# Two-layer Perceiver on one core: the experts over half of the tokens at a time, with the second attention's first steps among them

### What does this kernel compute?

```python
x = x + L0_xattn(ctx, ctx, layernorm(x), ...)      # softmax attention, 16 heads of 8, 1601 keys
x = x + L0_attn(layernorm(x), ...)                 # linear attention with cumulative sums
x = x + L0_ffn(layernorm(x), ...)                  # 8 experts, the best two of each token
x = x + L1_xattn(layernorm(x), ctx, ctx, mask, ...)# softmax attention again, other weights
x = x + L1_attn(layernorm(x), ...)
x = x + L1_ffn(layernorm(x), ...)

def _L0_ffn_ref(x, Wg, bg, W1, b1, W2, b2):        # E = 8, F = 128, H = 512
    gate_probs = jax.nn.softmax(x @ Wg + bg, axis=-1)
    _, top_idx = jax.lax.top_k(gate_probs, 2)
    selected = gate_probs * one_hot(top_idx).sum(-2)
    selected = selected / (selected.sum(-1, keepdims=True) + 1e-08)
    h = jax.nn.gelu(jnp.einsum('bsf,efh->bseh', x, W1) + b1)
    expert_out = jnp.einsum('bseh,ehf->bsef', h, W2) + b2[None, None]
    return jnp.einsum('bsef,bse->bsf', expert_out, selected)

def attention(q_in, ctx):                          # both cross attentions
    q, k, v = heads(q_in @ Wq + bq), heads(ctx @ Wk + bk), heads(ctx @ Wv + bv)
    return concat(softmax(q @ k.T / sqrt(8)) @ v) @ Wo + bo
```

### What does the change do?

Three things. First, the experts run in 16 steps: all eight over the first 512 tokens, then all eight over the other 512. Each expert's weights are loaded twice. Their buffers are now in `v_sb[1]`, `o_raw` and `probs` and no longer in `arena`. Second, between these steps stand, for the second attention, the keys (steps 2, 3), values (4 to 6) and all 32 maxima (12 to 15) of batch 0, the keys of batch 1 (7 to 10), and layer norm and query of the first half of the tokens (8, 9); those of the second half move into the loop of the first two batches. Third, at the start of the program ScalarE's queue issues the loads of the key and query weights, the constants of `dve_constants` are made after the queries' parts, keys are made in another order around the first half's queries, and the second half's compact queries are loaded later. The maxima taken ahead of their batch rise by three a batch up to ten instead of by ten in batch 0.

```diff
+        def begun(b):
+
+            return min(EARLY, 3 * b.number) if 0 <= b.number < B - 1 else 0
+
         def ahead_of_row(b):
 
-            return EARLY - 1 if 1 <= b.number < B - 1 else 0
+            return max(begun(b) - 1, 0)
 
         def slot(b, u):
 
...
-            start = b.number == 0
-            units = (2 * k, 2 * k + 1) if start and k < EARLY else (EARLY + k,)
+            first, more = begun(b), max(begun(b + 1) - begun(b), 0)
+            units = (first + 2 * k, first + 2 * k + 1) if k < more else (first + more + k,)
...
-        PROJ = [(w_k[0][:, :], a["wk0"]), (b_k[0][:, :], a["bk0"].rearrange("(c o) -> c o", o=1)),
-                (w_v[0][:, :], a["wv0"]), (w_q[0][:, :], a["wq0"]), (b_q[0][:, 0:1], a["bq0"].rearrange("(c o) -> c o", o=1)),
-                (b_v[0][:, :], a["bv0"].rearrange("(c o) -> c o", o=1)),
+        KEY_QUERY = [(w_k[0][:, :], a["wk0"]), (b_k[0][:, :], a["bk0"].rearrange("(c o) -> c o", o=1)),
+                     (w_q[0][:, :], a["wq0"]), (b_q[0][:, 0:1], a["bq0"].rearrange("(c o) -> c o", o=1))]
+        PROJ = [(w_v[0][:, :], a["wv0"]), (b_v[0][:, :], a["bv0"].rearrange("(c o) -> c o", o=1)),
...
+        def compact(e, g):
+
+            half = slice(NTOK // 2 * g, NTOK // 2 * g + NTOK // 2)
+            for slot, part in enumerate(Q_SLOT):
+                e.dma_start(q_compact[slot:QROWS:SLOTS, :, half], q_parts[:, part, half]).then_inc(d_qc[g], 16)
+
+        def act_compact(ac):
+            ac.wait_ge(s_qs, 3)
+            compact(ac, 0)
+
         def sp_xattn(sp, L):
             b0 = Bt(L, 0, 0)
-            sp.wait_ge(s_xnT, 2 * LN_OF[f"x{L}"] + 1)
-            chunk = NCH if L else 0
-            for g, ahead in ((0, NCH if L else 1), (1, NCH)):
-                for j in range(chunk, ahead):
+            if L == 0:
+                sp.wait_ge(s_xnT, 2 * LN_OF["x0"] + 1)
+                for j in range(NCH):
                     sp_stack(sp, b0, j)
-                chunk = ahead
-                sp.wait_ge(s_qs, 2 * L + g + 1)
-                half = slice(NTOK // 2 * g, NTOK // 2 * g + NTOK // 2)
-                for slot, part in enumerate(Q_SLOT):
-                    sp.dma_start(q_compact[slot:QROWS:SLOTS, :, half], q_parts[:, part, half]).then_inc(d_qc[g], 16)
-            for j in range(NCH):
-                sp_ctx(sp, b0 + 2, j)
-            for j in range(NCH):
-                sp_stack(sp, b0 + 1, j)
...
+        def xn_of(n, t):
+
+            return xn_late[:, t - 4, :] if n == LN_OF["x1"] and t >= 4 else xn[:, t, :]
...
         def pe_xattn(pe, L):
             b0, after = Bt(L, 0, 0), AFTER[L]
-            pe_keys_ahead(pe, b0, range(NCH if L else 1, NCH))
-            pe.wait_ge(s_qf, 2 * L + 2)
-            pe_keys_ahead(pe, b0 + 1, range(2))
-            for j in range(NCH):
-                wait(pe, s_V, nth(4, b0, j - 2))
-                pe_V(pe, b0, j, PVB + j % 2)
-            for u in range(UNITS):
-                pe_max(pe, b0, u, banks=AHEAD_BANKS)
-                if u in (PAIRS // 2, PAIRS + PAIRS // 2):
-                    pe_K_ahead(pe, b0 + 1, 2 + u // PAIRS)
-            pe_mrow(pe, b0)
+            if L == 0:
+                pe.wait_ge(s_qf, 2)
+                pe_keys_ahead(pe, b0 + 1, range(2))
+                for j in range(NCH):
+                    wait(pe, s_V, nth(4, b0, j - 2))
+                    pe_V(pe, b0, j, PVB + j % 2)
+                for u in range(UNITS):
+                    pe_max(pe, b0, u, banks=AHEAD_BANKS)
+                    if u in (PAIRS // 2, PAIRS + PAIRS // 2):
+                        pe_K_ahead(pe, b0 + 1, 2 + u // PAIRS)
+                pe.wait_ge(s_const, 6)
...
-            act_keys_ahead(ac, b0, range(NCH if L else 1, NCH))
-            act_keys_ahead(ac, b0 + 1, range(1))
-            for j in range(NCH):
-                act_V(ac, b0, j, PVB + j % 2)
-            act_keys_ahead(ac, b0 + 1, range(1, NCH))
+            if L == 0:
+                act_keys_ahead(ac, b0 + 1, range(1))
+                for j in range(NCH):
...
+        def dve_qparts(v, L, g):
+            half = slice(NTOK // 2 * g, NTOK // 2 * g + NTOK // 2)
+            v.wait_ge(s_qf, 2 * L + g + 1)
+            v_link(v, nc.vector.tensor_copy(q_parts[:, 0, half], q_full[:, half]))
+            v_link(v, nc.vector.tensor_tensor(q_rest[:, half], q_full[:, half], q_parts[:, 0, half], ALU.subtract))
+            v_link(v, nc.vector.tensor_copy(q_parts[:, 1, half], q_rest[:, half]))
+            nc.vector.tensor_tensor(q_parts[:, 2, half], q_rest[:, half], q_parts[:, 1, half], ALU.subtract).then_inc(s_qs, 1)
+
+        def dve_constants(v):
+            nc.vector.tensor_copy(ident_bf[:, :], ident).then_inc(s_const, 1)
+            v_link(v, nc.vector.tensor_copy(own_wide[QROWS:SROWS, :, :], own_pair.unsqueeze(2).broadcast_to([MROWS, PAIRS, 2 * S])))
+            v.wait_ge(d_proj, 16 * len(PROJ))
+            dve_wkr(v, 0)
+
...
-            for g in range(2):
-                half = slice(NTOK // 2 * g, NTOK // 2 * g + NTOK // 2)
-                v.wait_ge(s_qf, 2 * L + g + 1)
-                v_link(v, nc.vector.tensor_copy(q_parts[:, 0, half], q_full[:, half]))
-                v_link(v, nc.vector.tensor_tensor(q_rest[:, half], q_full[:, half], q_parts[:, 0, half], ALU.subtract))
-                v_link(v, nc.vector.tensor_copy(q_parts[:, 1, half], q_rest[:, half]))
-                nc.vector.tensor_tensor(q_parts[:, 2, half], q_rest[:, half], q_parts[:, 1, half], ALU.subtract).then_inc(s_qs, 1)
-            for u in range(UNITS):
-                dve_red(v, b0, u, banks=AHEAD_BANKS)
-            dve_mpart(v, b0)
-            dve_mrow(v, b0)
-            dve_bias(v, LN_OF[f"x{L}"], b_o[L])
+            if L == 0:
+                dve_qparts(v, 0, 0)
+                dve_normed(v, 0, 1)
+                dve_qparts(v, 0, 1)
+                dve_constants(v)
+                for u in range(UNITS):
+                    dve_red(v, b0, u, banks=AHEAD_BANKS)
+                dve_mpart(v, b0)
+                dve_mrow(v, b0)
+            else:
+                dve_stats(v, 1)
+                dve_normed(v, LN_OF["x1"], 1)
 
             def pair(b2, first, last):
                 for b in (b2, b2 + 1):
                     for k in range(UNITS):
-                        if k == UNITS - EARLY and (b + 1).exists():
-                            dve_mpart(v, b + 1)
                         if k == UNITS - 1:
                             if (b + 1).exists():
                                 dve_mrow(v, b + 1)
                             if not first:
                                 (dve_x if b.off else dve_norm)(v, b2 - 2)
+                            elif b.off:
+                                dve_bias(v, LN_OF[f"x{L}"], b_o[L])
+                        if k == 16 and first and b.off and L:
+                            dve_qparts(v, 1, 1)
                         for n, u in units_at(b, k):
                             dve_red(v, n, u)
+                            if u == UNITS - 1:
+                                dve_mpart(v, n)
...
-        w_1 = [carve(HALF + 512 * n, HID) for n in range(2)]
-        w_2 = [carve(HALF + 1024 + 512 * n, HID).rearrange("h (c f) -> h c f", c=HC) for n in range(2)]
-        hT = [carve(HALF + 2048 + 2048 * n, 2048).rearrange("h (c n) -> h c n", c=HC) for n in range(2)]
+        free_v = v_sb[1][:, :, :, :].rearrange("k t p e -> k (t p e)")
+        w_1 = [free_v[:, 512 * n:512 * n + HID] for n in range(2)]
+        w_2 = [free_v[:, 1024:1024 + HID].rearrange("h (c f) -> h c f", c=HC), o_raw[:, :, :]]
+        hT = [probs[:, 2 * n + 1:2 * n + 3, :].rearrange("h a n -> h (a n)").rearrange("h (c n) -> h c n", c=HC) for n in range(2)]
 
...
+            for s in range(STEPS):
+                e, n = s % E_, s % 2
+                if s == 0:
+                    sp.wait_ge(g_arena, 1)
+                wait(sp, m_w, s - 1)
+                sp.dma_start(w_1[n], at(flat1, e * (D * HID), D * HID).rearrange("(c h) -> c h", h=HID)).then_inc(d_w1[n], 16)
+                wait(sp, m_dn, s - 1)
+                sp.dma_start(w_2[n], at(flat2, e * (D * HID), D * HID).rearrange("(h c f) -> h c f", h=128, c=HC)).then_inc(d_exp[n], 16)
+                sp.dma_start(b_1[n][:, :], at(flatb, e * HID, HID).rearrange("(h c) -> h c", c=HC)).then_inc(d_exp[n], 16)
+                if 4 <= s < 4 + NCH:
+
                     sp.wait_ge(g_b2, 1)
+                    sp_stack(sp, Bt(1, 0, 0), s - 4)
+                if 12 <= s < 12 + NCH:
+                    sp_stack(sp, Bt(1, 0, 1), s - 12)
+                if s == 9:
                     for j in range(NCH):
-                        sp_stack(sp, Bt(1, 0, 0), j)
-            experts(pair)
+                        sp_ctx(sp, Bt(1, 0, 2), j)
...
+            def up(s):
+                half, n = s // E_, s % 2
+                pe.wait_ge(m_w, s + 1)
+                if s % E_ == 0:
                     pe.wait_ge(m_x, half + 1)
...
+                    if s >= MAX_FROM:
```

(200 more changed lines are left out.)

200 lines of the change are left out of this document (63 added, 137 removed).

### What does the profiler show before the change?

The page is one execution under the profiler, slowest core; times in us unless marked ns, Lnnn a source line. Parts: engine busy times, 40 slices in busy tenths (PEclk is TensorE's granted clock), DMA queues, the critical chain, the costliest instruction groups (busy, mean ns, idle before and its releaser), DMA issues.

```text
span 1201.9 us, 34226 instructions
## 1 busy us (share of the span) xinstructions
PE 1057.1 (88%) x14146; PEld 804.9 (67%) x14146; DVE 849.4 (71%) x1765; ACT 785.9 (65%) x1166; POOL 644.6 (54%) x568
## 2 busy tenths in 40 slices
PE   4699999999999996879898899999999999994644
PEld 1267777777777773448796377777777777774523
DVE  6778888888888836473114788888888888827577
ACT  2368887888878775243343378878888788674645
POOL 5947777677776601123210967777777777401400
PEclk9689999999999998579899699999999999996776
DMA  4735455554554440011310545554455544300000
GB/s 138 181 97 138 124 140 140 132 131 124 144 137 131 104 110 1 2 45 34 102 45 20 143 109 133 143 138 130 123 133 140 140 128 126 84 3 0 1 1 18
DMA packets 143339, 117.63 MB, mean 98 GB/s; under 512 B 47560, under 2 KB 128592, under 8 KB 143184
## 3 DMA queue, kind: packets, MB, share of 16 engines
q1 hardware_dynamic: 143184, 115.44, 36.7%
HBM read 33.02 MB, written 0.52 MB: 28 GB/s over the span
## 4 chain that ended last, share of the span: by engine, by line
PE 65%; DVE 24%; ACT 4%; issue 4%; POOL 2%; DMA 1%; SPq 1%; ACTq 0%; POOLq 0%; DVEq 0%
PE ps L437 14%; PE ps L452 13%; PE ps L464 12%; DVE row_max L757 9%; PE ps L418 6%; PE ps L412 5%; PE ps L1248 4%; PE ps L1236 3%; DVE max_parts L767 2%; DVE q_cur L774 1%; PE ps L479 1%; ACT probs L675 1%; PE ps L401 1%; PE ps L372 1%; DVE max_parts L765 1%
## 5 line engine op out<-in xcount | busy, mean ns | idle before, releaser
L757 DVE TENSOR_REDUCE row_max<-ps 128x1 f32<-128x401 f32 (+1 forms) x1024 | 554.6, 571 | 141.4 <-PE ps L437 125.1
L675 ACT ACTIVATE probs<-ps 128x1024 f32<-128x1024 f32 (+1 forms) x416 | 418.0, 1025 | 108.7 <-PE ps L452 99.3
L437 PE MATMUL ps<-arena,q_max 96*128 96x401 bf16 (+1 forms) x1024 | 328.4, 347 | 16.8 <-DVE row_max L757 8.0
L452 PE MATMUL ps<-q_cur,arena 112*128 112x128 bf16 (+1 forms) x3328 | 255.7, 220 | 7.9 <-ACT probs L675 5.1
L452 PEld LDWEIGHTS ps<-q_cur,arena 112*128 112x128 bf16 (+1 forms) x3328 | 218.7, 99 | 41.8 <-ACT probs L675 7.3
L464 PE MATMUL ps<-probs,v_sb 128*18 128x128 f32 x6656 | 212.6, 274 | 0.0
L464 PEld LDWEIGHTS ps<-probs,v_sb 128*18 128x18 f32 x6656 | 168.3, 98 | 37.3 <-issue 28.9
L849 POOL TENSOR_TENSOR k_rest<-k_rest,k_parts 128x512 f32<-128x512 f32 (+1 forms) x128 | 133.2, 1041 | 102.5 <-ACT k_rest L659 102.5
L689 POOL TENSOR_TENSOR ctx_r<-ctxT,ctx_r 128x512 fp32r<-128x512 f32 x84 | 107.6, 1281 | 123.6 <-ACT ctx_r L683 123.6
L437 PEld LDWEIGHTS ps<-arena,q_max 96*128 96x128 bf16 x1024 | 95.9, 100 | 115.9 <-DVE row_max L757 53.0
L418 PE MATMUL ps<-w_v,ctxT 128*128 128x128 f32 (+1 forms) x832 | 130.6, 279 | 0.0
(11 more groups left out here) (237 smaller groups left out, 1130.9 us busy)
## 6 DMA issues: line engine op xcount, KB each, us to landing
arena<-k_parts SPq DMA_DIRECT2D x576, 128.0 KB, 2.7
ctxT<-in_ctx SPq DMA_DIRECT2D x96, 256.0 KB, 2.9
arena<-in_w SPq DMA_DIRECT2D x16, 256.0 KB, 2.9
arena<-k_parts SPq DMA_DIRECT2D x192, 16.2 KB, 1.9
q_compact<-q_parts SPq DMA_DIRECT2D x24, 128.0 KB, 2.4
ctxT<-in_ctx SPq DMA_DIRECT2D x32, 32.5 KB, 2.9
x_tok<-in_x SPq DMA_DIRECT2D x1, 512.0 KB, 4.2
out<-x_tok SPq DMA_DIRECT2D x8, 64.0 KB, 1.6
```

The source lines that it names most:

```text
L437: nc.tensor.matmul(ps[:, max_bank(b, u, banks), 0:n], q_max[b.par][:, p, :, :], k_stack[b.par][0:QROWS, p, c0:c0 + n], start=True, stop=Tr ...
L452: last = nc.tensor.matmul(SC[buf_of(b, t)][0:KT[t], p // 4, 128 * (p % 4):128 * (p % 4) + 128], k_stack[b.par][:, p, 128 * t:128 * t + KT[ ...
L675: nc.scalar.activation(probs[0:KT[t], pbuf(b, t), :].rearrange("k (a c) -> k a c", a=2), SC[buf_of(b, t)][0:KT[t], :, :], ACT.Exp).then_in ...
L757: nc.vector.tensor_reduce(row_max[:, j, p:p + 1], ps[:, max_bank(b, u, banks), 0:MAX_PART[j][1]], axis=AX.X, op=ALU.max).then_inc(s_red, 1)
```

### How fast was the old version?

| what | us |
|---|---|
| median time | 1203.11 |
| the profiled execution's own time | 1203.71 |
| its span in the trace | 1201.9 |
| PE busy (L437, L452, L464, L418, L412, L1248, L1236, ...) | 1057.1 (88%) |
| DVE busy, of it row maxima L757 (1,024 of 0.571) | 849.4 (71%), 554.6 |
| ACT busy | 785.9 (65%) |
| POOL busy | 644.6 (54%) |
| one maximum's matmul, L437, mean of 1,024 | 0.347 |
| one stack DMA's issue on SyncE's queue (L317), six a chunk | 0.60 |
| window 594 to 648 us (experts): PE busy, granted clock | 54.00, 0.97 |
| window 648 to 688 us: PE busy, granted clock | 31.52, 0.72 |
| window 38 to 64 us: PE busy, granted clock | 17.77, 0.63 |

### What happened to the run time?

The kernel now needs 0.97% more time.

| | median, us | lowest to highest | ratio to before, 95% interval |
|---|---|---|---|
| before | 1202.76 | 1198.44 to 1203.57 (4 runs) | |
| after | 1213.99 | 1209.54 to 1220.40 (4 runs) | 1.0097 (1.0072 to 1.0121) |

Both traces, cut at the same marks, show where the time went. The marks are the first matmul of the key splitting (L412 before, L431 after) as the start of an attention's loop, the start of its last pair of exponentials as its end, the first down product, and the end of the last weighted addition into x_tok.

A forecast was written before the change was run, and what follows sets the result against it. TensorE was taken to bound the experts, with serial steps holding it up before the second attention. 1203 - 17 (moved steps) + 2 (loading) - 8 (start) = 1180 us, range 1166 to 1194.

The forecast's parts named there:

- experts and the gap behind them: Experts to second attention's loop: 37 us of serial steps move into the experts, some 20 return as TensorE time, 17 saved.
- the attentions' loops: Loops of both attentions: TensorE bounds the batches, so moving work between them by the maxima's new spacing gives nothing.
- the start: Program start: own_wide's 5.91 us and the bias leave the queries' path, keys begin earlier; 8 us saved.
- the loading term: Experts' weight loads: about 5 us and another 3 lost, about 5 saved by spreading key stacks; entered as 2 us lost.
- some 20 us of TensorE time: Experts: values 3.14, keys of batch 1 about 3.8, 32 maxima about 10, norm and query about 3 us on TensorE.
- the late load: Experts: next step's load takes 6.7 us against TensorE's 6.33, or 10.4 behind six stack issues; steps 5 to 8 lose about 5.
- a gain elsewhere: Key stacks issued in turn: the present wait, where a stack's issues held up the load, is saved, about 5 us.
- These cancel, less some 2 us: Experts' loading: late loads and queue losses against the saved stack wait, netted to 2 us lost.
- 5 + 3 - 5: Loading: about 5 us lost in steps 5 to 8, 3 at first maxima and ScalarE's queue, about 5 saved by spreading stacks.
- strongest way to slower: All 16 expert steps bound by loads and GpSimd's split at over 10 us, 4 us more each: about 1225 us; slower 0.06.
- the rest of the sum: Whole kernel: 1203 us before, less 17 for the moved serial steps, less 8 at the start.
- and gives nothing: Attention loops: the maxima's new spacing only moves work between batches that TensorE bounds; no gain.

### Why was the prediction wrong?

The prediction was 1180 us (1166 to 1194) and faster; measured was 1213.99 us, slower by 1.0% (0.7 to 1.2).

**Main cause.** The largest single cause is the order of the weight loads in the experts. The up weights of the next step were issued last: after the down product of two steps back, the down weights, the bias and, in eight of the sixteen steps, six key-stack DMAs of 0.6 us each on the same queue. TensorE then waited for issue, transfer (2.9 to 4.0 us) and GpSimd's split (2.3 us). With the up weights issued a step earlier, and nothing else altered, the experts took 124.2 instead of 135.9 us and the kernel 1204.14 instead of 1213.99 us, ratio to before 0.9999 (0.9978 to 1.0020). Several smaller causes in the loops of the two attentions add up to more: these loops took 406.0 instead of 390.7 us and 394.4 instead of 390.4, 19.4 us in all. With the early up weights, the old ten maxima ahead and the compact queries' loads spread over two batches the kernel took 1194.03 us, 0.9928 (0.9908 to 0.9948) of before.

Set beside the forecast by stages of the two traces: experts and the gap behind them were to give 15 us and cost 1.0; the attentions' loops were to stay and cost 19.4; the start was to give 8 and gave 4.2. Another 3.9 us are only another granted clock in the linear attention, whose code is the same. The two failed steps are the size of the loading term and the loops, which were put at nothing.

**The move itself: right.** The prediction said that the serial steps between experts and attention would leave and come back as some 20 us of TensorE time. The gap between the two went from 40.5 to 8.2 us. TensorE's busy time in the experts, with the early up weights, is 116.6 of 124.2 us; before it was 95.1 of 101, and with the last 1.6 us of the stage 96.7. So 20 us came back. Together, experts and gap took 143.1 us before, 144.1 after, and 132.4 with the early up weights: the saving was there, 10.7 us against the 15 to 17 forecast, and the load order took all of it.

**The load order: seen, and undersized.** This was one of the two steps that failed. The prediction put the late load at 10.4 us from the end of a down product to the next up product where a stack stands before it, and 10.4 it was (560.3 to 570.7), though the terms it names add up to 6.5 without and 10.2 with a stack, not to 6.7 and 10.4. But it counted 5 us for the first four steps with stacks and no late load for the last four, and then set the whole against a gain elsewhere ("These cancel, less some 2 us", where its own 5 + 3 - 5 is 3). The 5 was too low by its own numbers: a pair of steps is a down product, the 10.4 and an up product, 3.57 + 10.4 + 2.76 = 16.7 us where TensorE alone needs 12.7, so two pairs lose 8 us and four pairs 16. In the trace the four pairs took 17.0, 18.9, 18.5 and 20.5 us, and with the early up weights 14.7, 14.7, 16.1 and 15.6, so 13.8 less; 2.1 of it were lost again in the steps between, and 11.7 remained. The prediction's strongest way to slower named this same mechanism, for all sixteen steps at 4 us each; slower was given 0.06. Its 64 us, added to the rest of the sum (1203 - 17 - 8), would be 1242 us and not the 1225 it gives; the measured cost was 11.7 us.

**The attentions' loops: missed.** This was the other failed step. The prediction held that the new spacing of the maxima moves work between batches that TensorE bounds, "and gives nothing", and gave the second half's norm and query only TensorE's time. In the second attention batches 1 to 4 took 6.4, 6.0, 1.1 and 3.7 us more than before; from the loop's first matmul of the key splitting on, batch 0 took 1.7 less (24.3 against 26.0), so the excess of its interval lies ahead of the loop, in the 8.2 us of the gap. In batch 1 it was the second half's work, above all its query parts in one piece on VectorE: with the loads and the margin mended the batch still took 30.0 us, with VectorE's steps in smaller pieces 26.6, and without the work 24.5, as before. In batches 2 and 3, which began with six and nine units ahead instead of ten, it was the margin: TensorE waited for the last maxima and the row maximum, and ten ahead took 4.8 and 1.1 us away. In batch 4 it was the six compact-query loads in a row, which made a key stack late, 3.6 us here and 1.6 in the first attention. With ten ahead alone, batch 4 grew by 2.0 and 3.7 us in the two attentions, so the gain of the margin could only be kept once the stacks were in time.

**The start: right mechanism, half the size.** It was put at 8 us; the loop began 4.2 us earlier, of which 2.1 are an earlier row maximum of the first batch and the rest the bias's addition and the wait around it, which no longer stand behind that maximum. The widest conversion of the constants did leave the way, but the first maxima began at 35.4 instead of 38.1 us, since on TensorE 7.6 us of batch 1's keys and batch 0's values still stand in front of them, as the chain of waits of the kernel after shows:

```profile
27.59 3.75 PE ps L420 x4
31.34 3.89 PE ps L437 x26
35.44 15.50 DVE row_max L792 x32
```

The first attention's loop gave these 4 us back: its batch 0, with 3 instead of 10 maxima ahead, is 6.4 us shorter, its batches 1 to 4 together 8.3 us longer.

On SyncE's queue the Trainium skill ("Perfetto Trace Analysis", section "What "DMA-bound" means") says that a kernel can be bound by the sequencer that issues the DMAs, when its track is solid with DMA slices. This case's trace agrees, over a stretch of some ten microseconds: from 801.63 to 814.62 us the queue is full of issues (3.75 + 3.84 + 1.44 + 3.78 us), and the wait at 814.80 follows, while the 16 DMA engines are busy for 52% of that stretch. During the wait itself they are at 87%, so a part of the delay may be theirs; no run separates the two.

### What carries over to other kernels?

When work is moved into a stage that one engine bounds, list for that stage what its in-order DMA queue must issue in each step and in which order; a load belongs ahead of every wait and every bulk transfer that is not needed sooner. A step of 0.6 us per DMA is not small where 28 stand in a batch of 25 us. And serial steps on an engine with spare time can still cost their full length if they stand in one piece between two things that the bounding engine waits for: place them one at a time, and judge margins (units ahead, buffers) together, since one that is restored alone may show nothing.

### What did the runs show of the hardware?

One conversion on VectorE, `own_wide` (16x1024 float32 to bfloat16), took 5.9 us in the kernel before, 0.69 us after (at 30.14 us), and 1.55 us with the early up weights (at 33.10). Before, it started at 6.31 us, just after the second of GpSimd's two memsets (together 0.74 to 11.66 us, 5.43 each), and ended at 12.21, 0.55 us after it, as if it had waited for the memset and then done its work of some 0.7 us. The Trainium skill ("SBUF — State Buffer", section "SBUF: two separate sides") says of the pair of ports that VectorE and GpSimd share that, between a GpSimd operation and a VectorE operation that uses both of VectorE's ports, the one that starts first has the pair for the whole instruction and "the other fully blocks"; these times agree, though no run shows which ports the conversion used, and none took the memset away alone. By this reading most of the cost that the prediction took for the conversion's own was a memset's, and the change removed it by making the conversion later and leaving the second memset out of the start.

The same shows at the head of the second attention's loop, in the timeline of the kernel after: four norm tiles, 0.34 us each elsewhere, take 3.03 us in all and end at 681.87, just after GpSimd's subtraction (679.25 + 2.54 = 681.79).

```profile
678.84 3.03 DVE L385 TENSOR_SCALAR q_rest<-x_tok,mv,rstd 128x128 f32<-128x128 f32 x4
679.25 2.54 POOL L718 TENSOR_TENSOR ctx_r<-ctxT,ctx_r 128x512 fp32r<-128x512 f32 x2 [15.85 <-ACT ctx_r L712]
```

Stretches that the change leaves alone can differ by 4 us between two profiles with the granted clock (0.72 and 0.79 in the linear attention), as much as some of the effects here; the lengths of single batches were the better measure, save for batch 0: 30.9, 30.5 and 26.5 us for batches 1 to 3 of the second attention came out the same in the kernel after, with the early up weights and with the spread loads. Batch 0 of the first attention took 28.7, 31.3 and 28.8 us in three kernels whose code is the same there (the one with all three mends, the one with VectorE's steps also in smaller pieces, and the one without the second half's norm and query).
